# Mixture-of-experts blocks: the pieces of w1 and w2 become the operand that TensorE holds, and VectorE copies the weights of each block

### What is the reference?

```python
edge_index = jnp.stack([src, dst])
x = x + _L0_gnn_ref(_layernorm(x), edge_index, edge_type_64, ...)
x = x + _L0_ffn_ref(_layernorm(x)[None], gate_w, gate_b, w1, w2, w3)[0]

def _L0_ffn_ref(x, gate_w, gate_b, w1, w2, w3):      # 256 channels, 16 experts, 512 hidden
    probs = softmax(x @ gate_w + gate_b)
    top_probs, top_idx = top_k(probs, 2)             # two experts for each node
    dispatch = one_hot(top_idx) * (top_probs / sum(top_probs)), summed over the two
    h1 = x @ w1[e];  h2 = x @ w2[e]                  # (256, 512) for each expert e
    hidden = silu(h1) * h2
    expert_out = hidden @ w3[e]                      # (512, 256)
    return sum over e of expert_out[e] * dispatch[e]
```

### What was edited?

`first_half` swaps its operands: 128x128 pieces of w1 and w2 are held, and the 128 turned rows stream. Sixteen matmuls of 128 columns take the place of four of 512. The hidden values now come out with the hidden index on the partitions, as w3 needs them, so `turn_hid` on PE and `copy_ht` on ACT go, and `gated` writes `hid_t` directly.

The held pieces are read from fixed addresses: `copy_weights` on DVE copies the block's w1 and w2 (2048 columns of float32 on 128 partitions) from its expert's buffer to one of two buffers `w_block`, once for each block, two blocks ahead; DVE reads the expert and buffer of four blocks at a time into registers. PE waits for that copy (`f_cw`) and no longer for the weights' DMA. `xg` has three buffers, and POOL gathers a block further ahead. PE's loop has six blocks. Every expert gets at least one block.

```diff
+COPIED = 4
+XB = 3
...
             def gather_x(b):
-                f_tx.wait(pool, b - 2)
-                pool.indirect_dma_start(xg[:, b % 2, :], None, x3_table, bass.IndirectOffsetOnAxis(ap=slot_i[:, b:b + 1], axis=0)).then_inc(s_xg[b % 2], 16)
+                f_tx.wait(pool, b - XB)
+                pool.indirect_dma_start(xg[:, b % XB, :], None, x3_table, bass.IndirectOffsetOnAxis(ap=slot_i[:, b:b + 1], axis=0)).then_inc(s_xg[b % XB], 16)
...
-            gather_x(0)
+            for b in range(XB - 1):
+                gather_x(b)
             for b in range(BLOCKS):
-                if b + 1 < BLOCKS:
-                    gather_x(b + 1)
+                if b + XB - 1 < BLOCKS:
+                    gather_x(b + XB - 1)
...
-            c(v.tensor_scalar(x_cnt, front[1][:, :, ROUTED[1][1] - ROUTED[1][0]], float(P - 1), None, ALU.add))
+            c(v.tensor_scalar(x_cnt, front[1][:, :, ROUTED[1][1] - ROUTED[1][0]], 1.0, float(P - 1), ALU.max, ALU.add))
...
             event("experts").set(v)
+            f_cw.open(v)
+            def copy_weights(b):
+                if b % COPIED == 0:
+                    experts[:] = weights_of(mybir.EngineType.DVE, b, COPIED)
+                e, w = experts[b % COPIED]
+                f_w.wait(v, e)
+                f_h.wait(v, b - 2)
+                v.tensor_copy(w_block[:, b % 2, :], w[:, 0:2 * KC * HID]).then_inc(f_cw.sem, 1)
+            experts = []
+            for b in range(2):
+                copy_weights(b)
             c(v.tensor_tensor(gates[:, :, 1], top[:, :, 1], top[:, :, 0], ALU.subtract))
...
             def gated(b):
                 f_si.wait(v, b)
-                f_th.wait(v, b - 2)
-                v.tensor_tensor(hid[:, b % 2, :], act1[:, b % 2, :], bank[3 + b % 2][:, :], ALU.mult).then_inc(f_hid.sem, 1)
+                f_y.wait(v, b - 2)
+                v.tensor_tensor(hid_t[:, b % 2, :], act1[:, b % 2, :], bank[3 + b % 2][:, :], ALU.mult).then_inc(f_hid.sem, 1)
...
             for b in range(1, BLOCKS):
+                if b + 1 < BLOCKS:
+                    copy_weights(b + 1)
                 gated(b)
                 take_y(b - 1)
...
-            def first_half(b, i, e, w):
+            def first_half(b, i):
                 f_xt.wait(pe, b)
                 f_hid.wait(pe, b - 2)
-                f_w.wait(pe, e)
+                f_cw.wait(pe, b)
                 for m in range(2):
-                    for c in range(KC):
-                        at = (m * KC + c) * HID
-                        ins = pe.matmul(bank[1 + 2 * m + i][:, :], xg_t[:, i, c * P:(c + 1) * P], w[:, at:at + HID], start=(c == 0), stop=(c == KC - 1))
+                    for h in range(HC):
+                        for c in range(KC):
+                            at = (m * KC + c) * HID + h * P
+                            ins = pe.matmul(bank[1 + 2 * m + i][:, h * P:(h + 1) * P], w_block[:, i, at:at + P], xg_t[:, i, c * P:(c + 1) * P], start=(c == 0), stop=(c == KC - 1))
                 ins.then_inc(f_h.sem, 1)
-            def turn_hid(b, i):
...
-            with pe.Fori(0, BLOCKS // 2 - 1) as it:
-                for i in range(2):
-                    b = it * 2 + 1 + i
-                    (_, w_before), (e, w) = weights_of(b - 1, 2)
-                    turn_hid(b - 1, i)
-                    first_half(b, 1 - i, e, w)
-                    turn_x(b + 1, i, it * 16 + 32)
-                    second_half(b - 1, i, w_before)
+            with pe.Fori(0, (BLOCKS - 4) // (2 * XB)) as it:
+                for k in range(2 * XB):
+                    b = it * (2 * XB) + 3 + k
+                    i = (3 + k) % 2
+                    first_half(b, i)
+                    turn_x(b + 1, (4 + k) % XB, it * 32 + 16 * ((4 + k) // XB + 1))
+                    second_half(b - 1, 1 - i)
```

More of the change, by code:

```diff
@@ L164, in node_tiles, with weights_of @@
                                                              skip_runtime_bounds_check_because="a node tile is a count of NODE_TILES comparisons, capped")[1]
+        def weights_of(engine, b, n):
+            regs = nc.values_load_multi_w_load_instructions(
+                be_i[0:1, bass.ds(b, n), :].rearrange("p b k -> p (b k)"), engines=[engine], min_val=0, max_val=NX - 1,
+                skip_runtime_bounds_check_because="VectorE caps the expert at NX - 1 and masks the buffer with WB - 1")[1]
+            return [(regs[2 * k], w_expert[:, bass.ds(nc.s_assert_within(regs[2 * k + 1], 0, WB - 1, skip_runtime_bounds_check_because="masked with WB - 1"), 1), :].rearrange("p a n -> p (a n)")) for k in range(n)]
         kv_table = dram("kv_table", (NP, 2 * D))
@@ L418, in build @@
         r_eq, r_lo, r_ht, r_hp = (Count(sem(n)) for n in ("r_eq", "r_lo", "r_ht", "r_hp"))
-        f_tx, f_xt, f_h, f_si, f_hid, f_th, f_ht, f_y, f_yc = (
-            Stage(sem(n)) for n in ("f_tx", "f_xt", "f_h", "f_si", "f_hid", "f_th", "f_ht", "f_y", "f_yc"))
+        f_cw, f_tx, f_xt, f_h, f_si, f_hid, f_y, f_yc = (Stage(sem(n)) for n in ("f_cw", "f_tx", "f_xt", "f_h", "f_si", "f_hid", "f_y", "f_yc"))
         s_wx, f_w = sem("s_wx"), Stage(sem("f_w"))
-        s_xg = [sem(f"s_xg{i}") for i in range(2)]
+        s_xg = [sem(f"s_xg{i}") for i in range(XB)]
         s_ys = [sem(f"s_ys{i}") for i in range(YB)]
@@ L1442, in _ @@
             event("dexp").set(act)
-            for s in (f_xt, f_si, f_ht):
+            for s in (f_xt, f_si):
                 s.open(act)
@@ L1455, in silu @@
                 act.activation(act1[:, i, :], bank[1 + i][:, :], ACT.Silu).then_inc(f_si.sem, 1)
-            def copy_ht(b, i):
-                f_th.wait(act, b)
-                f_y.wait(act, b - 2)
-                act.activation(hid_t[:, i, :], bank[5][:, :], ACT.Copy).then_inc(f_ht.sem, 1)
             copy_xt(0, 0)
@@ L1464, in _ @@
             copy_xt(1, 1)
-            copy_ht(0, 0)
             silu(1, 1)
             copy_xt(2, 0)
-            copy_ht(1, 1)
             silu(2, 0)
@@ L1721, in turn_x @@
                 ins.then_inc(f_tx.sem, 1)
-            def weights_of(b, n):
-                regs = nc.values_load_multi_w_load_instructions(
-                    be_i[0:1, bass.ds(b, n), :].rearrange("p b k -> p (b k)"), engines=[mybir.EngineType.PE], min_val=0, max_val=NX - 1,
-                    skip_runtime_bounds_check_because="VectorE caps the expert at NX - 1 and masks the buffer with WB - 1")[1]
-                return [(regs[2 * k], w_expert[:, bass.ds(nc.s_assert_within(regs[2 * k + 1], 0, WB - 1, skip_runtime_bounds_check_because="masked with WB - 1"), 1), :].rearrange("p a n -> p (a n)")) for k in range(n)]
@@ L1738, in first_half, with second_half @@
                 ins.then_inc(f_h.sem, 1)
-            def turn_hid(b, i):
+            def second_half(b, i):
+                ((_, w),) = weights_of(mybir.EngineType.PE, b, 1)
                 f_hid.wait(pe, b)
-                f_ht.wait(pe, b - 1)
-                for c in range(HC):
-                    ins = pe.transpose(bank[5][:, c * P:(c + 1) * P], hid[:, i, c * P:(c + 1) * P], ident[:, :])
-                ins.then_inc(f_th.sem, 1)
-            def second_half(b, i, w):
-                f_ht.wait(pe, b)
@@ L1756, in _ @@
             event("experts").wait(pe)
-            first_half(0, 0, *weights_of(0, 1)[0])
+            first_half(0, 0)
             turn_x(1, 1, 16)
-            with pe.Fori(0, BLOCKS // 2 - 1) as it:
-                for i in range(2):
-                    b = it * 2 + 1 + i
-                    (_, w_before), (e, w) = weights_of(b - 1, 2)
-                    turn_hid(b - 1, i)
-                    first_half(b, 1 - i, e, w)
-                    turn_x(b + 1, i, it * 16 + 32)
-                    second_half(b - 1, i, w_before)
-            (_, w_before), (e, w) = weights_of(BLOCKS - 2, 2)
-            turn_hid(BLOCKS - 2, 0)
-            first_half(BLOCKS - 1, 1, e, w)
-            second_half(BLOCKS - 2, 0, w_before)
-            turn_hid(BLOCKS - 1, 1)
-            second_half(BLOCKS - 1, 1, w)
+            assert (BLOCKS - 4) % (2 * XB) == 0
+            for b in (1, 2):
+                first_half(b, b % 2)
+                turn_x(b + 1, (b + 1) % XB, 16 * ((b + 1) // XB + 1))
+                second_half(b - 1, 1 - b % 2)
+            with pe.Fori(0, (BLOCKS - 4) // (2 * XB)) as it:
[5 more added lines that the diff above has]
+                    second_half(b - 1, 1 - i)
+            first_half(BLOCKS - 1, 1)
+            second_half(BLOCKS - 2, 0)
+            second_half(BLOCKS - 1, 1)
 _INS = {"x": "x", "src": "src", "dst": "dst", "typ": "edge_type_64", "query_emb": "L0_gnn_query_emb",
```

17 lines of the change are left out of this document (7 added, 10 removed).

### Where does the old version spend its time?

How to read it: one execution, slowest core, us unless ns; L and a number is a source line. 1 busy time by engine, 2 the same in 40 slices (tenths; PEclk the granted TensorE clock), 3 DMA queues, 4 the chain that set the end, 5 groups by cost and what they waited for, 6 DMA issues and landing times.

```text
span 1248.4 us, 21191 instructions
## 1 busy us (share of the span) xinstructions
PE 1013.8 (81%) x5668; PEld 697.9 (56%) x5669; DVE 836.6 (67%) x1804; ACT 697.5 (56%) x2443; POOL 773.6 (62%) x797
## 2 busy tenths in 40 slices
PE   5996567878788778877787775926999999999996
PEld 3553345666566556665565553913666665666663
DVE  5835789999999999999999889793211211122121
ACT  4754048988898889988898833712222222222221
POOL 4867777777777777777774372013666565656653
PEclk9997679999999999999999879556999999999998
DMA  6214888878888888888886500643535426543322
GB/s 193 85 65 158 273 264 263 261 249 257 259 261 256 256 259 269 258 263 260 276 257 199 189 1 1 218 152 79 139 51 125 113 48 193 125 119 93 46 47 25
DMA packets 115127, 215.53 MB, mean 173 GB/s; under 512 B 21291, under 2 KB 59227, under 8 KB 115035
## 3 DMA queue, kind: packets, MB, share of 16 engines
q0 software_dynamic: 49536, 132.19, 37.5%
q1 hardware_dynamic: 63979, 81.09, 20.4%
q10 hardware_dynamic: 1520, 1.18, 0.3%
HBM read 191.60 MB, written 22.80 MB: 172 GB/s over the span
## 4 chain that ended last, share of the span: by engine, by line
PE 40%; DVE 20%; POOL 17%; issue 16%; DMA 5%; DVEq 1%; ACT 1%; ACTq 0%; POOLq 0%; PEldq 0%
POOL ring L569 16%; PE qe_ps L1737 12%; PE bank L1752 8%; DVE ring L801 5%; PE bank L1737 4%; DVE acc L813 2%; DVE ring L795 2%; DMA out<-y_st,slot_i 2%; PE bank L1744 2%; PE qe_ps L1497 2%; PE bank L1497 2%; DMA ring<-kv_table,src_idx 2%; DVE q L1110 1%; PE qe_ps L1720 1%; PE qe_ps L1498 1%
## 5 line engine op out<-in xcount | busy, mean ns | idle before, releaser
L569 POOL DMA_INDIRECT ring<-kv_table,src_idx x440 | 423.5, 962 | 141.0 <-issue 132.2
L1344 ACT ACTIVATE wv<-ring,wgt 128x64 f32<-128x64 f32 x1672 | 416.8, 341 | 0.9 <-PE bank L1601 0.5
L1561 PE MATMUL qe_ps<-q,hot_t 128*128 x1320 | 204.5, 294 | 123.5 <-DVE ring L801 111.8
L1561 PEld LDWEIGHTS qe_ps<-q,hot_t 128*128 128x128 bf16 x1320 | 121.7, 103 | 181.9 <-issue 159.0
L1737 PE MATMUL qe_ps<-ring,xg_t 128*128 x384 | 178.4, 601 | 2.6 <-DVEq L94 2.6
L616 POOL DMA_INDIRECT out<-y_st,slot_i x64 | 104.1, 1627 | 116.6 <-DVE y_st L1155 67.9
L1601 PE MATMUL bank<-wv,hotf 128*128 128x260 f32 x588 | 163.6, 407 | 9.7 <-DVE acc L813 9.7
L801 DVE TENSOR_TENSOR ring<-ring,qe_ps 128x512 f32<-128x512 f32 x220 | 148.1, 676 | 0.2
L795 DVE TENSOR_TENSOR ring<-ring,bank 128x1024 f32<-128x1024 f32 x110 | 133.3, 1211 | 20.8 <-DMA ring<-kv_table,src_idx 15.1
L1455 ACT ACTIVATE act<-qe_ps 128x512 f32<-128x512 f32 x64 | 38.2, 597 | 184.5 <-PE qe_ps L1737 93.7
L807 DVE TENSOR_REDUCE score<-ring 128x16 f32<-128x1024 f32 x110 | 133.2, 1211 | 0.3
(11 more groups left out here) (324 smaller groups left out, 1599.9 us busy)
## 6 DMA issues: line engine op xcount, KB each, us to landing
ring<-in_w SPq DMA_DIRECT2D x48, 512.0 KB, 4.9
d_row<-d_rows SPq DMA_DIRECT2D x55, 256.0 KB, 5.6
t_row<-t_rows SPq DMA_DIRECT2D x55, 256.0 KB
ring<-kv_table,src_idx POOLq DMA_INDIRECT x440
kv_table<-ring SPq DMA_DIRECT2D x26, 256.0 KB, 2.0
x_table<-ring SPq DMA_DIRECT2D x26, 128.0 KB, 1.8
out<-acc SPq DMA_DIRECT2D x26, 128.0 KB, 1.8
ring<-kv_table SPq DMA_DIRECT2D x6, 512.0 KB, 7.7
```

The source lines that it names most:

```text
L569: pool.indirect_dma_start(ring[:, u, place(g) * D:(place(g) + 2) * D], None, kv_table, bass.IndirectOffsetOnAxis(ap=src_idx[:, 4 * g + u:4 ...
L1344: ins = act.activation(wv[:, g % WV_N, u, h, 0:HD], v_rows(g)[:, u, h * HD:(h + 1) * HD], ACT.Copy, scale=w[:, col:col + 1])
L1561: ins = pe.matmul(q_ps[p % AHEAD][:, u * D:(u + 1) * D], hot_t[:, p // 4 % HB_N, hot_cols(p, u)], tile_of(q3, q_tiles[p % 4])[:, k * D:(k ...
```

### How fast was the old version?

| | |
|---|---|
| median of 3 executions | 1247.38 us (1244.98 to 1248.19) |
| the profiled execution's own time | 1250.28 us |
| its span | 1248.4 us |
| PE busy | 1013.8 us (81%) |
| DVE / ACT / POOL busy | 836.6 (67%) / 697.5 (56%) / 773.6 us (62%) |
| granted TensorE clock, mean of the span | 0.915 |
| first matmul of the expert stage | 855.6 us |
| last scatter issued | 1239.3 us |

### What was predicted before the run?

TensorE (PE) was taken to bound the expert stage. Terms -21.7 + 0.2 + 3.4 - 0.9 - 0.3 = -19.3 us took the profiled 1250.28 us to 1231.0; the runs' median lies 2.9 lower, so 1228, range 1219 to 1246.

### What happened to the run time?

The edit saved 1.1% of the run time.

The changed kernel took 1231.99 us, the median of 4 executions (1230.18 to 1236.03). The kernel before took 1246.18 us on the same chip (4 executions, 1244.27 to 1248.19). The ratio is 0.989, with an interval of 0.986 to 0.992. The gain is 14.2 us where 19.3 were forecast. The profiled execution took 1230.18 us, its span is 1228.4 us.

What follows compares the result with a forecast made beforehand.

Steps and rivals of the forecast that it cites:

- rival C: Register read before second_half is not hidden by PE's queue: 1250 us, or 1275 if wholly bare; chance 0.06.
- rival B: first_half's narrow pairs of weight load and matmul run at 0.124 us each: 1256 us; chance 0.05.
- the third buffer and the copy cancel: On POOL, the buffer's added slack and the copy's delay offset each other; 3 us of 3.3 us of waits remain.
- x: Time per block by which VectorE's copy holds POOL up; taken as 0.3 us, with ends of none and 1.21.
- The pair: One weight load and matmul in first_half, taken as 0.110 us; 32 a block, 21.7 us gained over 62 periods.
- the waits: PE's waits for gathered blocks when POOL's scatter waits for the one before to land: 3 us remain of 3.3.
- the same sum: POOL's time in the expert stage, 325.6 + 51x us, set against PE's 343 us.
- rival A: VectorE's copy locks POOL out, x = 1.21: 1268 us; chance 0.11, a third of it with x 0.34 to 0.8, still faster.
- its signs: For rival A: POOL's scatter and gather rows 0.5 us longer or more on average, PE waiting for gathered rows.
- The start: Before first_half(0), a register read (0.75) and two copies (2.42) stand ahead of the gates: +3.4 us, up to 5.6.
- The forecast's sign: If the forecast is right, the timeline shows the first first_half at about 859 us.
- The end: second_half(63) comes about 1.6 us sooner, but the last scatter keeps its place: nothing gained.

Runs made afterwards that it cites:

- e7: Kernel before with VectorE's copies of w1 and w2 added, old operand order, turn_hid and two row buffers kept: 1254.85 us, ratio 1.0051.
- e8: Changed kernel with first_half streaming 64 of the 128 turned rows behind block 1: 1235.56 us, ratio 0.9907.
- e3: Changed kernel with ScalarE making the weight copies instead of VectorE: 1229.17 us, ratio 0.9847.
- e1: Changed kernel again, with the expert number masked to 0 to 15 before it is waited for: 1233.76 us, ratio 0.9885.
- e5: Changed kernel with VectorE's copy cut to 32 of 2048 columns behind block 1, waits and register reads kept: 1230.82 us, ratio 0.9858.
- e6: Changed kernel with each block's weights copied twice on VectorE, once into a spare stretch: 1248.96 us, ratio 1.0014.
- e12: Same as e11 but with four buffers of gathered rows: 1222.84 us, ratio 0.9809.
- e11: Changed kernel, three row buffers, f_hid opened early, VectorE copying for blocks 0 and 1 and ScalarE for all later ones: 1226.52 us, ratio 0.9845.

### Why was the prediction right, and where it was off?

**On TensorE the mechanism held; on POOL it held only in part.** The swap on PE is the gain (e7 has all but the swap and the third buffer, and is slower than before), turn_hid's 0.43 us went, the register read is covered (PE idle before second_half by issue in 1.1 us altogether, in two pieces of 0.57 and 0.50 right behind a wait, where nothing was queued to cover it: rival C did not happen), and pairs at 0.124 (rival B) did not either. The step that did not hold is the one in which the third buffer and the copy cancel: x came out nearly twice as large as taken. The sum of the terms came to 19.3 us and 14 were measured; two terms carry the difference.

**The pair, 0.110 taken, 0.1116 measured.** The earlier trace rows gave 0.109 and the earlier trace rows 0.107; I took the value just above them. The 0.0016 us are a twentieth of a microsecond a block, 32 x 0.0016 = 0.05, and 62 of them 3.1 us: -18.6 in place of -21.7. With 32 instructions a block and 62 blocks, the third digit of a pair is a term of the sum. The Trainium skill ("TensorE: Matmul & The Clock Gate", section "LDWEIGHTS (loading the stationary operand)") gives columns / 1.2 ns for a weight load, by which 128 columns are an estimated 107 ns. e8's floor of 110 ns agrees within 3%; by that rule alone the gain would have been put too high, as mine was.

**x, 0.3 taken, 0.57 measured, and the waits: 3.0 us forecast, a lag of 3.8 and 9.9 measured.** I had the two effects, the third buffer and the copy, cancel. By the same sum POOL needs 325.6 + 51 x 0.57 = 354.7 us; less 9.3 because its waits for DMA fell from 43.7 to 34.4, that is 345.4 against PE's 345.8. The sum leaves the copy out of 12 blocks, so that it comes so near is in part luck, but the traces say the same directly. From the first scatter to the last POOL took 368.7 us before, 46 of them waiting for a block's result (beyond the 0.43 us that stand ahead of every scatter), so it needed 323. In the changed kernel it took 350.3 us with 5 of such waits, 345 needed; in e3, with the copies on ScalarE, 323 again. POOL sits at PE's pace, so any delay of its DMAs becomes a wait of PE, and the size of the wait differs from execution to execution.

The prediction had this case, but not in its forecast: x between 0.34 and 0.8 is the third of rival A that is "still faster", a chance of about 0.04. PE waited for gathered rows, as its signs say; POOL's three rows were 0.57 us longer in sum, though each alone by 0.1 to 0.33 us only, under the 0.5 named there. That the time still lies near the forecast is owed to a range that took in x up to 0.7, and in part to luck: the profiled execution had little lag, e1's had 6 us more.

I had read x from the edge stage's gathers, 80 ns for 0.48 us of VectorE, and scaled it. There POOL and VectorE start independently; here the copy begins just when POOL has work queued. Where a single gather of gates lies beside the copy it grows by nearly all of the overlap: at 1001.34 the copy has 1.02 us left, and the gather is 1.84 - 0.95 = 0.89 us longer. The rule of the Trainium skill ("SBUF — State Buffer", section "SBUF: two separate sides") is that such a copy locks GpSimd out for the whole instruction. For the single gather it was closer than my reading; taken for x it would have given 1.22, further off than my 0.3. Two things keep x at 0.57. The 62 copies behind the start lie beside POOL's three instructions for 0.95 us each on average, so a fifth falls on POOL's gaps and waits. And what counts is which began first: POOL's instructions that began while a copy ran grew by 23.8 us in 28.5 us of overlap, those already under way by only 12.1 in 30.5. The copies lost little in return: they took 1.22 us in the middle and 1.53 at most. That VectorE's copy is the cause of the longer rows is shown by e3 and e5, and that its length counts by e6.

**The start, +3.4 forecast, +3.2 measured** (a from 4.5 to 7.7), by the steps given: a register read and two copies ahead of the gates. The forecast's sign, a first first_half at about 859, was not met (855.10), because the table was ready 3.7 us sooner in this execution. The copy was 1.22 us (forecast 1.21). The Trainium skill ("VectorE: DVE Perf Modes", section on the perf-mode tier table) has 1227 ns for it, and the trace agrees. Between the first two first_halves 8.55 - 7.38 = 1.2 us went where 0.9 were forecast, 0.16 of them in the first one itself, at the low clock. **The end**: stretch c is 7.1 and 7.3 us; it keeps its length, as said, because the last scatter waits for the one before it.

**The medians.** -18.6 + 3.2 - 1.2 + 0.1 to 6.2 of lag make -16.5 to -10.4 us. The measured difference, -14.2, lies inside; so does e1's, -13.5.

**What stays open.** Where the remaining lag of e3 to e5 (2.4 to 6.0 us, POOL free of the copy) comes from is only read, not tested: the longest wait of each stands behind two scatters, in two blocks running, that waited 2.8 to 3.8 us for the one before to land. The traces say what those two have in common. Before the longest wait of e5 they show (SP loads an expert's weights, three DMAs, the first two of them in the row shown):

```profile
1073.27 0.90 SPq L1268 DMA_DIRECT2D ring<-in_w  x2
...
1081.54 1.63 POOL L624 DMA_INDIRECT out<-y_st,slot_i  x1 [3.46 <-DMA out<-y_st,slot_i]
1082.35 0.89 SPq L1268 DMA_DIRECT2D ring<-in_w  x2
...
1083.48 0.99 POOL L614 DMA_INDIRECT ring<-x_table,slot_i  x1 [0.30 <-issue]
...
1088.91 1.63 POOL L624 DMA_INDIRECT out<-y_st,slot_i  x1 [3.19 <-DMA out<-y_st,slot_i]
```

The gather of 1083.48 is the one that PE waited for until 1089.68, 6.2 us after its issue, where 2.8 is the middle. In the trace of before, 12 of the 64 scatters took 5.9 to 7.3 us to land and the others 3.7 to 4.0; those 12 stand one by one beside the 12 loads of weights that fall into the stage, and 12 of POOL's 13 waits for DMA are theirs. In all 14 profiles, each of PE's 21 waits for rows of more than 0.4 us behind the start ended with the landing of a gather issued between 0.7 us before and 2.9 us after the start of such a load. So the delays come with the loads, and most of the waits over 1 us stand behind two loads that follow each other by 8 to 10 us. No run moved a load, so this is a reading of the traces and not a test. Four buffers cover it (e12), but e11 with three had little of it in its profile.

### What carries over to other kernels?

A bound that gets shorter meets the next one: here PE's period fell towards POOL's, and half the length of a copy that was hidden on VectorE was enough to bring POOL up to it, which showed as waits that change from one execution to the next. A float32 copy of 128x2048 within SBUF is shorter on VectorE (1.22 us) than on ScalarE (1.91 us), but only VectorE's held up the indirect DMAs that POOL issued beside it; with four buffers the kernel was faster for having it on ScalarE, with three that could not be told from noise. More buffers move a lag to the end unless its cause goes as well: four buffers gained nothing that can be told with VectorE's copies, and 4 us with ScalarE's.
